# Two spare decay tiles in SBUF beside three PSUM banks in a selective-scan and expert kernel

## The chip, the cores and the metric

The kernel runs on one core of one Trainium2 chip. The metric is the device time of one execution in microseconds (us). The time shown is the median of 3 runs; beside it stands one further execution that the profiler recorded.

A core has five engines that run their own instruction streams and meet at semaphores: TensorE (PE, with its weight loads shown as PEld), VectorE (DVE), ScalarE (ACT), GpSimd (POOL) and SyncE (SP, which here issues nearly all transfers). The on-chip memories are SBUF and PSUM; PSUM is used in eight banks of 128 x 512 floats.

## The reference

The input is 2 sequences of 4096 tokens of 256 floats. One layer is a selective scan with two branches, added to the input, and then a layer of 8 experts of which each token uses 2, added again:

```
xz = hn @ in_proj.T;  x, z = split(xz);  x = silu(causal_conv(x))       # 512 channels
for each branch r in (1, 2):
    dt, B, C = split(x @ xr_proj.T);  delta = softplus(dt @ dtr_proj.T + bias)
    dA = exp(delta * A);  dBu = delta * x * B                           # 512 channels x 16 states
    h[t] = dA[t] * h[t-1] + dBu[t];  y_r[t] = sum over states of h[t] * C[t]
    y_r = (y_r + D_r * x) * silu(z)
x1 = x_in + (y_1 - y_2) @ out_proj.T
out = x1 + t + sum over the 2 chosen experts of weight * (gelu(t' @ W1 + b1) @ W2 + b2)
```

Here hn and t are layer norms of the residual stream, and t' is t normalised again. All is float32.

## The kernel before

The tokens are cut into chunks of T = 512; the two sequences alternate, so that there are NCH = 16 chunks. A loop runs over pairs of chunks. In a chunk the 512 channels x 2 branches x 16 states form 16,384 recurrences of 512 steps. They are laid out as 128 tiles of 128 partitions by 512 steps, tile i being number jj = i % 4 of unit un = i // 4; a chunk has 32 units of four tiles.

For one unit these steps follow each other, on different engines:

- SP spreads delta and delta * x over the partitions (`spread_group`, L1225, for four units at a time, into `rep`, two buffers).
- ACT makes the decays, dA = exp(delta * A), one instruction for a tile (`decay`, L711, the activation in L722).
- DVE or POOL multiplies delta * x by B for the four tiles into `ring` in SBUF. On DVE (`b_product`, L892, L899) the row of B comes from a PSUM bank that PE has filled; on POOL (`b_product`, L1105, L1114) it is read from `BC` in SBUF. 14 of the 32 units are done on DVE and 18 on POOL.
- DVE runs the four scans (`scans`, L903, L916), tiles 0 and 1, then other work, then tiles 2 and 3. A scan reads the decay and the product and writes the states over the product.
- ACT copies the last state of the four tiles (`keep_last`, L704), for which it waits for the unit's last scan.
- POOL multiplies the states by C in two halves of two tiles (`c_product`, L1117, L1126); the first half waits for the unit's second scan and the second for its fourth.
- PE sums over the states into `ybank` (`nsum`, L447, L455), two units later.

Between these, unit by unit and written out in the program, stands everything else. A chunk's expert layer is carried out while the next chunk is scanned: each expert takes four units, with the first matrix in two (`first_pe`, L473), the bias-add out of the bank (`first_act`, L729) and the gelu (L735) on ACT, and the second matrix in two (`second_pe`, L482), whose result DVE adds to `acc` (L944). The gelu is followed by a load of ACT's table for Exp, and preceded by one for Gelu. The conv, layer norm, routing and projections have their own units. In the units of the conv ACT copies a block of x and scales it (`x_act`, L656), DVE adds the other taps (`conv_dve`, L873, L878 and L881), and frees the bank for PE. Each engine works through its list in order: an instruction that waits holds up all behind it on that engine.

The decays lie in three PSUM banks, `dA[0]` to `dA[2]`, used in turn (`DA_BANK`, L43; tiles 126 and 127 begin the turn anew). The other five banks are `bank`, four that all matmuls share, and `ybank`. A decay waits until the last scan that read its bank is done. ACT issues in unit un the decays of tiles 4 un + 3 to 4 un + 6, that is the fourth of this unit and the first three of the next, then `keep_last`, and then the unit's other work. So the fourth tile's decay of a unit stands behind the other work that ACT has in the unit before.

Of the kernel before, what the change touches and what calls it, by code (L numbers as in the profile page):

```python
# [7 lines left out]
ALU = mybir.AluOpType  # L8
ACT = mybir.ActivationFunctionType

P = 128
# [28 lines left out]
ON_POOL = [un for un in range(UNITS) if un not in ON_DVE]  # L40
NBANK = 4
DBANKS = 3
DA_BANK = [i % DBANKS for i in range(TILES - 2)] + [0, 1]  # L43
LN_EPS = 1e-5
RMS_EPS = 1e-6
N_FRONT, N_WEIGHTS = 3, 15
# [18 lines left out]
SCAN0 = NG * UG  # L65
NSUM0 = RING
CARRIED = FFN_AT // UE
KEPT0 = UNITS


# [90 lines left out]
def mamba_moe_kernel(nc, x_d, win_d, convw_d, convb_d, wx_d, dtw_d, dtb_d, alog_d, dskip_d, wout_d,  # L161
# [5 lines left out]
    with ExitStack() as ctx:  # L167
# [66 lines left out]
        w2_tail = ring[:].rearrange("p a b -> p (a b)")[:, 0:(E + 2) * HB * DM].rearrange("p (e h) -> p e h", e=E + 2)  # L234

        dA = [ctx.enter_context(nc.psum_tensor(f"dA{i}", [P, T], F32)) for i in range(DBANKS)]
        bank = [ctx.enter_context(nc.psum_tensor(f"bank{i}", [P, T], F32)) for i in range(NBANK)]
        ybank = ctx.enter_context(nc.psum_tensor("ybank", [P, T], F32))

# [386 lines left out]
        def _(act):  # L626
# [84 lines left out]
            def decay(c, first, count):  # L711

                for i in range(first, first + count):
                    un, jj = divmod(i, N4)
                    a = decay_column(un, jj)
                    if jj == 0:
                        rep_ready(act, c, un)
                    before = i - 1
                    while DA_BANK[before] != DA_BANK[i]:
                        before -= 1  # L720
                    act.wait_ge(scan_done, SCAN0 + TILES * c + before + 1)
                    act.activation(dA[DA_BANK[i]][:, :], rep[:, un // UG % 2, jj, 0, :], ACT.Exp,  # L722
                                   scale=Asc[:, a:a + 1]).then_inc(dA_done, 1)

            def first_act(name, g, ph):
# [69 lines left out]
            with act.Fori(0, NCH // 2) as cc:  # L795
                for k in range(2):
                    c = 2 * cc + k
                    ph = loop_phase(c)
                    chain = Chain(act, act_step, pre_steps + c * ACT_STEPS)
                    for un in range(UNITS):  # L800
                        pu, nxt, nun = UNITS * k + un, c + (un + 1) // UNITS, (un + 1) % UNITS
                        decay(c, NG * un + DBANKS, NG - DBANKS)
                        decay(nxt, NG * nun, DBANKS)
                        keep_last(cc, pu)
                        if un - 1 in DT_AT:
                            q, br = DT_AT[un - 1]
                            delta_act(NB * (c if q else c + 1), q, br, ph)
                        if un in DT_AT:
                            q, br = DT_AT[un]
                            n = NB * (c if q else c + 1) + q  # L810
                            dt_act(q, br, ph, chain, (rep_in[br], 16 * N4 * N4 * n))
                        if un == XLN_AT:
                            xln_act(c + 1)
                        if un == YBAR_AT:
                            ybar_act(c)
                        if un == T_AT:
                            t_act(ph)
                        if un == TOP_AT:
                            gate_act(c)
                        if un == ACC_AT:  # L820
                            acc_act(c)
                        if un == CT_AT:
                            ct_act(c, ph)
                        ffn_act(un, ph)
                        if un in Z_AT:
                            b = 2 * Z_AT.index(un)
                            z_act((b, b + 1), ph)
                        if un == ZSILU_AT:
                            zsilu_act(ph)
                        if un == HN_AT:  # L830
                            hn_act(ph)
                        if un in X_AT:
                            b = X_AT.index(un)
                            x_act(c + 1, 1 - k, b, ph, chain, *([ph.freed(("x", b - 2))] if b >= 2 else []))
                        if un == SILU_AT:
                            silu_act(1 - k, ph)
                        if un == XP_AT:
                            xp_act(1 - k, ph)
                    assert chain.n == ACT_STEPS, chain.n
# [22 lines left out]
        def _(dve):  # L862
# [40 lines left out]
            def scans(cc, pu, jjs, ph):  # L903
                k, un = divmod(pu, UNITS)
                c = 2 * cc + k
                if jjs[0] == 0:
                    if un in ON_DVE:
                        if un:
                            ph.wait_freed(dve, ("bt", un))
                    else:  # L910
                        dve.wait_ge(b_pool, len(ON_POOL) * c + ON_POOL.index(un) + 1)
                for jj in jjs:
                    i = NG * un + jj
                    s = states(pu, jj)[:, 0, :]
                    dve.wait_ge(dA_done, TILES * c + i + 1)
                    dve.tensor_tensor_scan(s, dA[DA_BANK[i]][:, :], s, h[:, k, i:i + 1], ALU.mult,  # L916
                                           ALU.add).then_inc(scan_done, 1)

            def gated(c, k, q, chain):
# [469 lines left out]
```

## Time and profile before

| | |
|---|---|
| median of 3 runs | 4405.99 us (4399.65 to 4410.66) |
| the profiled execution | 4403.42 us, its span 4401.6 us |
| busy share of the span | PE 86%, DVE 84%, POOL 82%, ACT 70%, PEld 43% |
| mean granted TensorE clock | 0.905 of full speed |
| DVE: scans (L916) | 2048, in 2485.1 us |
| DVE: B products (L899) | 225, in 509.0 us |
| POOL: C products (L1126) and B products (L1114) | 2218.3 us and 1310.2 us |
| ACT: decays (L722) | 2051, in 1364.5 us |

The span is the time from the first to the last instruction recorded. Busy time counts neither waits nor register, branch and semaphore instructions. In the lists of groups, "idle before" is the time that the engine stood still just ahead of these instructions, and the names behind "<-" say what ended it. In the timeline, neighbouring instructions of one kind are merged ("x3"), and the idle time in brackets is that ahead of the first.

### The profile page before, as it was taken

What the parts mean: (1) busy time and instruction counts of PE and PEld (TensorE: products, weight loads), DVE (VectorE), ACT (ScalarE), POOL (GpSimd) and SP (SyncE); (2) the same over time, 40 slices, a digit from 0 to 9 for tenths busy, and PEclk for the clock granted to TensorE, in tenths of its full rate; (3) what the DMA queues carried; (4) which work ended last, traced back from release to release, by engine and by line L of the source; (5) the groups of instructions that cost most, each with busy time, mean ns of one, the idle gap of its engine ahead of it and who ended that gap; (6) DMA issues with size and microseconds to landing.
All of it is one profiled execution on the core that took longest, in us unless ns stands there. A gap on an engine that the chain in (4) does not pass through costs nothing.

```text
span 4401.6 us, 54242 instructions
## 1 busy us (share of the span) xinstructions
PE 3777.9 (86%) x13386; PEld 1900.8 (43%) x13386; DVE 3716.9 (84%) x4111; ACT 3082.9 (70%) x4793; POOL 3628.4 (82%) x1676
## 2 busy tenths in 40 slices
PE   5888888888888888888888888888888988888989
PEld 2444444444434434444444444344343444434456
DVE  6798988979889898988989898898988889898851
ACT  4777767677677767777677776777777776777753
POOL 4888888988888888888889888898888888888840
PEclk8899998989899889989889998998989988898999
DMA  5354444535445363453635444453544545354450
GB/s 144 101 131 110 120 116 120 140 101 136 106 107 144 103 153 101 116 130 97 150 105 139 103 111 123 124 139 104 133 108 115 124 113 143 101 128 118 105 174 5
DMA packets 210633, 521.88 MB, mean 119 GB/s; under 512 B 45914, under 2 KB 73186, under 8 KB 210116
## 3 DMA queue, kind: packets, MB, share of 16 engines
q1 hardware_dynamic: 209860, 516.58, 46.2%
q8 instruction: 130, 2.13, 0.2%
q14 instruction: 259, 2.12, 0.2%
q10 hardware_dynamic: 384, 1.05, 0.1%
HBM read 235.26 MB, written 11.67 MB: 56 GB/s over the span
## 4 chain that ended last, share of the span: by engine, by line
PE 45%; DVE 21%; issue 18%; ACT 11%; SPq 2%; DMA 1%; DVEq 1%; POOL 0%; ACTq 0%; POOLq 0%
PE bank L482 13%; PE bank L473 13%; DVE ring L916 11%; PE ybank L455 5%; PE bank L517 3%; PE bank L427 2%; PE bank L419 2%; DVE bank L878 2%; ACT dA L722 2%; DVE ring L899 2%; SPq L1234 2%; DVE acc L944 2%; ACT g L735 1%; PE bank L436 1%; PE bank L465 1%
## 5 line engine op out<-in xcount | busy, mean ns | idle before, releaser
L916 DVE TENSOR_TENSOR_SCAN ring<-dA,h,ring 128x512 f32<-128x512 f32 x2048 | 2485.1, 1265 | 461.3 <-ACT dA L722 437.8
L1126 POOL TENSOR_TENSOR ring<-ring,BC 128x1024 f32<-128x1024 f32 x1024 | 2218.3, 2183 | 518.0 <-DVE ring L916 517.8
L722 ACT ACTIVATE dA<-rep,Asc 128x512 f32<-128x512 f32 x2051 | 1364.5, 686 | 640.1 <-DVE ring L916 595.7
L1114 POOL TENSOR_TENSOR ring<-rep,BC 128x2048 f32<-128x2048 f32 x289 | 1310.2, 4534 | 66.4 <-DMA BC<-bc_rows 49.6
L482 PE MATMUL bank<-w2b,g 128*128 128x256 f32 x4128 | 1111.8, 430 | 161.7 <-ACT g L735 67.2
L473 PE MATMUL bank<-tT,w1b 128*128 128x512 f32 x2064 | 1041.5, 646 | 115.7 <-DVE u L881 57.7
L482 PEld LDWEIGHTS bank<-w2b,g 128*128 128x128 f32 x4128 | 879.2, 218 | 494.2 <-issue 261.4
L473 PEld LDWEIGHTS bank<-tT,w1b 128*128 128x128 f32 x2064 | 392.6, 203 | 745.9 <-issue 612.7
L455 PE MATMUL ybank<-ring,sel 128*32 128x512 f32 x4096 | 612.3, 645 | 101.3 <-DVE zs L925 61.7
L729 ACT ACTIVATE g<-bank,b 128x512 f32<-128x512 f32 x532 | 353.9, 683 | 383.6 <-PE bank L473 382.3
L899 DVE TENSOR_TENSOR ring<-rep,bank 128x2048 f32<-128x2048 f32 x225 | 509.0, 2262 | 10.6 <-DMA rep<-dd 10.6
L944 DVE SCALAR_TENSOR_TENSOR acc<-bank,comb,acc 128x256 f32<-128x256 f32 x552 | 236.5, 470 | 122.7 <-PE bank L482 119.0
L455 PEld LDWEIGHTS ybank<-ring,sel 128*32 128x32 f32 x4096 | 89.1, 110 | 449.5 <-issue 292.3
L465 PE MATMUL bank<-dbl,bsel 32*128 32x512 f32 x450 | 256.9, 651 | 29.0 <-ACT g L729 12.4
L735 ACT ACTIVATE g<-g 128x2048 f32<-128x2048 f32 x133 | 254.1, 1911 | 1.8
L444 PE MATMUL bank<-dbl,dtw 32*128 32x512 f32 x260 | 151.7, 668 | 58.5 <-ACT g L729 57.7
L419 PE MATMUL bank<-hnT,win 128*128 128x512 f32 x272 | 148.5, 676 | 46.5 <-DVE u L881 45.6
L735 ACT ACT_TABLE_LOAD x130 | 166.8, 1283 | 8.6 <-ACT g L729 2.8
L745 ACT ACT_TABLE_LOAD x128 | 164.2, 1283 | 2.3
L465 PEld LDWEIGHTS bank<-dbl,bsel 32*128 32x128 f32 x450 | 66.9, 185 | 210.8 <-issue 139.2
L517 PE MATMUL bank<-wout,zs 128*128 128x256 f32 x544 | 141.7, 419 | 1.6 <-DVE zs L925 1.6
L517 PEld LDWEIGHTS bank<-wout,zs 128*128 128x128 f32 x544 | 111.7, 211 | 48.5 <-issue 28.5
(124 smaller groups left out, 2461.0 us busy)
## 6 DMA issues: line engine op xcount, KB each, us to landing
rep<-dd SPq DMA_DIRECT2D x2056, 128.0 KB, 2.3
BC<-bc_rows SPq DMA_DIRECT2D x268, 256.0 KB, 7.4
w1b<-in_w SPq DMA_DIRECT2D x129, 512.0 KB, 4.1
w2b<-in_w SPq DMA_DIRECT2D x129, 512.0 KB, 3.5
xln<-in_x SPq DMA_DIRECT2D x18, 512.0 KB, 5.9
out<-acc SPq DMA_DIRECT2D x18, 512.0 KB, 5.7
x<-in_x SPq DMA_DIRECT2D x17, 512.0 KB, 6.7
ring<-in_w SPq DMA_DIRECT2D x10, 512.0 KB, 10.7
```

The source lines that it names most:

```text
L455: ins = pe.matmul(ybank[D32 * jj:D32 * (jj + 1), :], sel[:, br, :], products(pu, jj)[:, 0, :], start=(br == 0 and ng == 0), stop=(br == BR ...
L465: ph.full(pe.matmul(ph.tile(("bt", un))[:, :], bsel[rows, ng, :], dbl[rows, k, :], start=True, stop=True), ("bt", un))
L473: ins = pe.matmul(ph.tile(name)[:, :], w1b[:, k, tok(hb)], tT[:, k, :], start=(k == 0), stop=(k == KD - 1))
L482: ins = pe.matmul(ph.tile(name)[:, i * DM:(i + 1) * DM], g[:, hb, tok(2 * name[-1] + i)], w2b[:, hb * DM:(hb + 1) * DM], start=(hb == 0), ...
L517: ins = pe.matmul(ph.tile(("out", s))[:, i * DM:(i + 1) * DM], zs[:, b, tok(2 * s + i)], wout[:, b, :], start=(b == 0), stop=(b == NB - 1))
L722: act.activation(dA[DA_BANK[i]][:, :], rep[:, un // UG % 2, jj, 0, :], ACT.Exp, scale=Asc[:, a:a + 1]).then_inc(dA_done, 1)
L729: ph.free(act.activation(g[:, hb, :], ph.tile(name)[:, :], ACT.Identity, bias=b1[:, e, hb:hb + 1]), name)
L735: act.activation(g[:, :, :], g[:, :, :], ACT.Gelu).then_inc(g_done, 1)
L899: ins = dve.tensor_tensor(states(pu, 0, N4), rep[:, un // UG % 2, :, 1, :], brow_tile, ALU.mult)
L916: dve.tensor_tensor_scan(s, dA[DA_BANK[i]][:, :], s, h[:, k, i:i + 1], ALU.mult, ALU.add).then_inc(scan_done, 1)
L1114: pool.tensor_tensor(states(pu, 0, N4), rep[:, un // UG % 2, :, 1, :], row, ALU.mult).then_inc(b_pool, 1)
L1126: pool.tensor_tensor(products(pu, 2 * half, 2), states(pu, 2 * half, 2), row, ALU.mult).then_inc(hc_done, 1)
```

## The change

Two more tiles for decays, `dA[3]` and `dA[4]`, are allocated in SBUF. `AHEAD` names ten units; at the end of a unit's decays ACT issues one or two more than before. The fourteen tiles so issued early go to the spares: `decay_slots` gives each tile its place, 3 or 4 for these, and the three banks in turn for the other 114. In ten cases the early tile is the fourth of the next unit (tiles 7, 23, 27, 31, 43, 51, 55, 59, 91, 123), in four it is also the first of the unit after that (28, 44, 60, 92). A decay waits for the scan that read its place before, or, where that lies further back than seven tiles, for the scan seven tiles before. The scan reads the decay from its new place. The special turn for tiles 126 and 127 is gone, as 114 is a multiple of three. No other instruction is added, removed or moved.

```diff
-DA_BANK = [i % DBANKS for i in range(TILES - 2)] + [0, 1]
+SPARES = 2
+AHEAD = {0: 1, 4: 1, 5: 2, 6: 1, 9: 2, 11: 1, 12: 1, 13: 2, 21: 2, 29: 1}
...
+def decay_slots():
+
+    spare = {NG * (un + 2) - 1 + n: DBANKS + n for un, ahead in AHEAD.items() for n in range(ahead)}
+    assert (TILES - len(spare)) % DBANKS == 0
+    slots, turn = [], 0
+    for i in range(TILES):
+        slots.append(spare[i] if i in spare else turn % DBANKS)
+        turn += i not in spare
+    return slots
+
+
+DA_SLOT = decay_slots()
...
         dA = [ctx.enter_context(nc.psum_tensor(f"dA{i}", [P, T], F32)) for i in range(DBANKS)]
+        dA += [sb(f"dA_spare{i}", [P, T]) for i in range(SPARES)]
...
                     before = i - 1
-                    while DA_BANK[before] != DA_BANK[i]:
+                    while DA_SLOT[before % TILES] != DA_SLOT[i] and before > i - DBANKS - 2 * SPARES:
                         before -= 1
                     act.wait_ge(scan_done, SCAN0 + TILES * c + before + 1)
-                    act.activation(dA[DA_BANK[i]][:, :], rep[:, un // UG % 2, jj, 0, :], ACT.Exp,
+                    act.activation(dA[DA_SLOT[i]][:, :], rep[:, un // UG % 2, jj, 0, :], ACT.Exp,
...
                     for un in range(UNITS):
-                        pu, nxt, nun = UNITS * k + un, c + (un + 1) // UNITS, (un + 1) % UNITS
-                        decay(c, NG * un + DBANKS, NG - DBANKS)
-                        decay(nxt, NG * nun, DBANKS)
+                        pu = UNITS * k + un
+                        first = NG * un + DBANKS + AHEAD.get(un - 1, 0)
+                        end = NG * (un + 1) + DBANKS + AHEAD.get(un, 0)
+                        decay(c, first, min(end, TILES) - first)
+                        decay(c + 1, 0, max(end - TILES, 0))
                         keep_last(cc, pu)
...
-                    dve.tensor_tensor_scan(s, dA[DA_BANK[i]][:, :], s, h[:, k, i:i + 1], ALU.mult,
+                    dve.tensor_tensor_scan(s, dA[DA_SLOT[i]][:, :], s, h[:, k, i:i + 1], ALU.mult,
```

## Rows read from the trace of the kernel before

**Rows 1.** Busy time by engine, second chunk: stretch, length, busy us (instructions), clock, DMA.
```profile
326.80:585.80 259.00, 224.14 (x802) 111.50 (x800) 229.38 (x250) 189.13 (x297) 226.88 (x104) 0.91 0.48 122
```

**Rows 2.** Chain that ended last, shares of the span by engine.
```profile
PE 45%; DVE 21%; issue 18%; ACT 11%; SPq 2%; DMA 1%; DVEq 1%; POOL 0%; ACTq 0%; POOLq 0%
```

**Rows 3.** Groups: count, then busy us, mean ns, idle us before, releaser.
```profile
L916 DVE TENSOR_TENSOR_SCAN ring<-dA,h,ring 128x512 f32<-128x512 f32 x2048 | 2485.1, 1265 | 461.3 <-ACT dA L722 437.8
L1126 POOL TENSOR_TENSOR ring<-ring,BC 128x1024 f32<-128x1024 f32 x1024 | 2218.3, 2183 | 518.0 <-DVE ring L916 517.8
L722 ACT ACTIVATE dA<-rep,Asc 128x512 f32<-128x512 f32 x2051 | 1364.5, 686 | 640.1 <-DVE ring L916 595.7
L1114 POOL TENSOR_TENSOR ring<-rep,BC 128x2048 f32<-128x2048 f32 x289 | 1310.2, 4534 | 66.4 <-DMA BC<-bc_rows 49.6
```

**Rows 4.** Timeline, second chunk, scans behind a decay: start, us, engine, idle before.
```profile
372.45 1.28 DVE L916 TENSOR_TENSOR_SCAN ring<-dA,h,ring 128x512 f32<-128x512 f32 x1 [3.25 <-ACT dA L722]
...
382.91 1.28 DVE L916 TENSOR_TENSOR_SCAN ring<-dA,h,ring 128x512 f32<-128x512 f32 x1 [3.45 <-ACT dA L722]
...
392.28 3.63 DVE L916 TENSOR_TENSOR_SCAN ring<-dA,h,ring 128x512 f32<-128x512 f32 x3 [1.59 <-ACT dA L722]
...
418.68 1.28 DVE L916 TENSOR_TENSOR_SCAN ring<-dA,h,ring 128x512 f32<-128x512 f32 x1 [2.19 <-ACT dA L722]
...
434.58 1.28 DVE L916 TENSOR_TENSOR_SCAN ring<-dA,h,ring 128x512 f32<-128x512 f32 x1 [0.99 <-ACT dA L722]
...
443.95 1.28 DVE L916 TENSOR_TENSOR_SCAN ring<-dA,h,ring 128x512 f32<-128x512 f32 x1 [2.33 <-ACT dA L722]
...
456.40 3.63 DVE L916 TENSOR_TENSOR_SCAN ring<-dA,h,ring 128x512 f32<-128x512 f32 x3 [3.84 <-ACT dA L722]
...
516.44 1.28 DVE L916 TENSOR_TENSOR_SCAN ring<-dA,h,ring 128x512 f32<-128x512 f32 x1 [2.72 <-ACT dA L722]
...
571.99 1.28 DVE L916 TENSOR_TENSOR_SCAN ring<-dA,h,ring 128x512 f32<-128x512 f32 x1 [1.59 <-ACT dA L722]
```

**Rows 5.** Timeline, second chunk, unit 9: bias-add out of a matmul bank.
```profile
411.01 0.69 ACT L729 ACTIVATE g<-bank,b 128x512 f32<-128x512 f32 x1 [0.68 <-PE bank L473]
```

**Rows 6.** Line L980 alone: count, shortest, median and longest in ns.
```profile
L980 DVE TENSOR_TENSOR eq<-iota,i x17: 224/2225/2233, 142.5 to 4282.0; 128x64 f32<-128x64 f32 x17
```

**Rows 7.** Timeline, second chunk, POOL and DVE around L980.
```profile
400.25 4.32 POOL L1126 TENSOR_TENSOR ring<-ring,BC 128x1024 f32<-128x1024 f32 x2
...
402.45 2.21 DVE L980 TENSOR_TENSOR eq<-iota,i 128x64 f32<-128x64 f32 x1
```

**Rows 8.** Timeline, second chunk, POOL's operations ahead of the scans of rows 4.
```profile
369.25 0.20 POOL L1135 TENSOR_TENSOR rs<-mv,rs 128x4 f32<-128x4 f32 x1
...
378.36 2.18 POOL L1126 TENSOR_TENSOR ring<-ring,BC 128x1024 f32<-128x1024 f32 x1 [1.98 <-DVE ring L916]
...
386.41 4.55 POOL L1114 TENSOR_TENSOR ring<-rep,BC 128x2048 f32<-128x2048 f32 x1
...
431.49 4.53 POOL L1114 TENSOR_TENSOR ring<-rep,BC 128x2048 f32<-128x2048 f32 x1
...
440.26 4.51 POOL L1114 TENSOR_TENSOR ring<-rep,BC 128x2048 f32<-128x2048 f32 x1
...
449.02 4.51 POOL L1114 TENSOR_TENSOR ring<-rep,BC 128x2048 f32<-128x2048 f32 x1
...
505.61 10.74 POOL L1126 TENSOR_TENSOR ring<-ring,BC 128x1024 f32<-128x1024 f32 x5
...
565.44 6.44 POOL L1126 TENSOR_TENSOR ring<-ring,BC 128x1024 f32<-128x1024 f32 x3
```

**Rows 9.** Timeline, second chunk, around tile 28's scan and behind the conv.
```profile
384.27 2.19 POOL L1126 TENSOR_TENSOR ring<-ring,BC 128x1024 f32<-128x1024 f32 x1 [3.73 <-DVE ring L916]
...
386.29 2.45 DVE L916 TENSOR_TENSOR_SCAN ring<-dA,h,ring 128x512 f32<-128x512 f32 x2
...
438.14 1.98 PE L473 MATMUL bank<-tT,w1b 128*128 128x512 f32 x4 [0.84 <-DVE u L881]
```

## The prediction

> **What bounds the kernel now.** I read the views from the whole to the place. First the busy time of one chunk, the second one, 259.00 us long: VectorE (DVE) works 229.38 us of it, GpSimd (POOL) 226.88, TensorE (PE) 224.14 by its modelled ends, ScalarE (ACT) 189.13 [rows 1]. No engine is full; three are near 87%. Then the chain that ended last: PE 45%, DVE 21%, "issue" 18%, ACT 11% [rows 2]. So the end is set by hand-overs between engines, mostly by matmuls, and an idle microsecond of DVE is not by itself a microsecond of the end. Then the costliest groups: 2048 scans of 1265 ns stand idle for 461.3 us, and 437.8 of these end with a decay of ACT; a decay takes 686 ns, POOL's C product of two tiles 2183 ns and its B product of four 4534 ns; POOL idles 517.8 us for scans [rows 3]. Last the single waits of that chunk: nine scans, each of a unit's fourth tile, waited 3.25, 3.45, 1.59, 2.19, 0.99, 2.33, 3.84, 2.72 and 1.59 us for their decay, 21.95 us together [rows 4]. In order they are tiles 23, 27, 31, 43, 51, 55, 59, 91 and 123. The reader sees in each row the scan's start and, in brackets, the idle time ahead of it: the start less the bracket is when DVE was ready (tile 27: 382.91 - 3.45 = 379.46).
>
> **What is removed.** These nine tiles are among the fourteen that get a spare. Their decays are issued a unit earlier, ahead of ACT's long work (gelu, its table loads, the conv's copies), so all nine waits for ACT go: 21.95 us a chunk, 351 us in 16 chunks, if nothing takes their place. The fourteen decays cost nothing new: 14 x 0.686 us stand earlier on ACT's queue and are missing later. Behind them are the carry copy, the dt step and the bias-add out of the matmul bank (L729), for which PE waits; at tile 43's unit that bias-add waited 0.68 us for PE anyway [rows 5], so one extra decay is covered there and the second is not. No DMA moves: the rep transfers wait for the first decay of a group, and none of those changes its place by more than one decay. That ACT now writes SBUF: no such Exp is in the trace; the nearest rows are 0.69 us for L729, which writes SBUF, and 0.686 us for the decay [rows 3, 5]. I take the same, and a tenth either way is 1 us of ACT a chunk.
>
> **What is added: the scan's second SBUF operand.** Until now a scan read the decay in PSUM and the product in SBUF; for fourteen tiles it reads both in SBUF, while POOL works in SBUF too. The trace has one large-enough test of this, L980, a 128x64 DVE operation on two SBUF operands: 224 ns at best, 2225 ns at the median of 17 [rows 6]. In this chunk it starts at 402.45, as the second of two C products begins (400.25 + 4.32/2 = 402.41), and ends at 404.66, 0.09 after that product's end at 404.57 [rows 7]. It sat out the whole POOL operation. So I take it that each spare scan waits for the end of the POOL operation in flight. The bounds are zero (only L980 behaves so) and that full rest; I take the rest, since the row is of the same engine, same operands. That the scan itself runs in 1265 ns from SBUF is not shown either; a tenth more or less would be 14 x 0.13 = 1.8 us a chunk.
>
> Now site by site, POOL's operation in flight when DVE was ready [rows 8]. Tile 23: POOL is in its short operations, 0.20. Tile 27: the C product that began at 378.36 ends at 380.54, 1.08 after 379.46. Tile 31: B product to 390.96, ready at 390.69, 0.27. Tile 43: by the pattern of tile 27, 1.08. Tile 51: B product 431.49 to 436.02, ready 433.59, 2.43. Tile 55: B product 440.26 to 444.77, ready 441.62, 3.15. Tile 59: 449.02 to 453.53, ready 452.56, 0.97. Tile 91: five C products in a row of 2.15 each, the fourth ends at 514.20, ready 513.72, 0.48. Tile 123: three in a row to 571.88, ready 570.40, 1.48. Together 11.14: half of the removed wait comes back as a wait for POOL. Net on DVE: 21.95 - 11.14 = 10.81 us a chunk. At tile 51 it is a loss, 2.43 against 0.99.
>
> The four tiles that are a unit's first (28, 44, 60, 92) have no wait now, so there the spare can only cost. Tile 28: scan at 386.29, POOL's C product before it ends at 386.46 and its B product starts at 386.41 [rows 8, 9]. If DVE is first it waits 0.17; if POOL is, 386.41 + 4.55 - 386.29 = 4.67. I take the first, as the scan's start is 0.12 ahead.
>
> Whether POOL is held in turn, its next product waiting while the scan runs, is bounded by 0 and 1.27 us a site: in rows 7 POOL's products are not longer beside L980, but that reads only 64 columns. I take the full hold. On this the Trainium skill has a rule ("SBUF — State Buffer", Who interferes with whom): the shared pair of ports is an exclusive lock for the whole instruction, and a VectorE instruction with two SBUF inputs contends with a GpSimd one that reads SBUF. By that rule the hold is full; by the row alone it could be zero, and the sum below would then be about 2 us a chunk better.
>
> **What of it lies on the path.** Tiles 23 to 31: the matmuls and ACT's work set the end here, and DVE running ahead only ends in a wait for the next matmul. What is left is that ACT, after the gelu and after the Silu, has one decay less to issue: 2 x 0.69 = 1.4 us gained. Tile 43: two less, one of them given back ahead of the bias-add: 0.7 gained. Tiles 51 and 55: behind these scans stand the conv steps of DVE, and a matmul waited 0.84 us for the conv's result at 438.14 [rows 9], so the conv is on the path. Scan 51 moves from 434.58 to 436.02, 1.44 later, and holds up POOL's next products by 1.3; the B product then ends at about 446.05 and scan 55 starts there and not at 443.95, 2.1 later. Tile 59 gives this back (ready 454.7, POOL's B product to about 456.1, before 456.40), and tile 60 falls in a C product of 2.18 that POOL would not have been in before: I leave the stretch 1.7 us late, bounds 0 (no hold of POOL) and 2.1. Tile 91: gain 2.72 - 0.48 = 2.2, of which tile 92 behind a C product gives back all or nothing; I take half, 1.1. Tile 123: 0.1. Sum: -1.4 - 0.7 + 1.7 - 1.1 - 0.1 = -1.6 us a chunk, -26 us in 16. The profiled execution took 4403.4 us (span 4401.6); 4403.4 - 26 = 4377.8, and as the median of the runs shown is 2.6 above it, 4380.
>
> **Rivals.**
> A: DVE sets the pace after all, so that its net comes through: 10.81 less some 1.1 for each of the four first tiles, 6.4 us a chunk, 102 us: 4304; with nothing lost at those four, 173 us: 4233. For it speaks the size of the 437.8 us; against it that DVE has 21% of the chain and PE 45% [rows 2].
> B, slower: at tiles 28 and 44 POOL's B product takes the port first. The place is the scan right behind DVE's own B product; the price is 4.67 us each, against gains just before of 3.45 - 1.08 = 2.37 and 1.11; it decides as soon as the scan comes 0.12 us later than in rows 8 and 9. Then these two stretches turn from -2.1 into (4.67 - 2.37) + (4.67 - 1.11) = +5.9, the sum into +6.4 a chunk, +102: 4508 with both lost; with tile 28 alone +2.3 + 1.4 over my sum, about 4440. Against it: the 0.12, and that matmul waits can swallow part.
> C: the waits move and nothing comes of it. DVE arrives sooner at the next unit's first tile and waits there for a decay or a matmul, since ACT's own pace is set by PE. Then 4406, within 5 us. For it speaks rows 2; against it that ACT has fewer decays to issue right after its long work.
>
> **How the numbers follow.** My forecast 0.42, own range 4345 to 4405 (with no hold of POOL, and with tile 92 lost). A 0.15, B 0.28, C 0.15. Holding 8 in 10 means going into A to 4300 and into B to 4465, and leaving out A's lower and B's upper end. A measurement tells about 0.3%, 13 us, from no change. Faster by more: 0.32 of my 0.42, all of A, 0.01 of C, 0.48. Within: 0.08 of mine and 0.12 of C, 0.20. Slower: the rest, 0.32.
>
> **What would show it.** In the profile of the changed kernel the idle time of the scans behind ACT should fall from 437.8 to about 100 us, and scans that read a spare should last 1.27 us plus their wait, up to 4 us at tiles 51 and 55, their group's mean near 2.1. If they last 1.27 us throughout, the port step is wrong. C products behind a spare scan should show up to 1.3 us more; if not, the hold of POOL is wrong. Scans of tiles 28 and 44 near 6 us would be rival B. Should the waits be gone, the scans short and the time still the same, the path lies with PE and ACT alone. The prediction is wrong if the time falls below 4345 or rises past 4405.

## The result, and the profile after

The changed kernel takes 4339.91 us (median of 4 runs, 4339.26 to 4345.22); four runs of the kernel before beside it took 4407.17 (4399.65 to 4410.66). The ratio is 0.9853, with a 95% interval of 0.9839 to 0.9867: 67 us faster, where 26 were forecast. The profiled execution has a span of 4338.3 us against 4401.6, at a mean granted clock of 0.902 against 0.905.

First the busy times of the profile after, and then its chain that ended last, by engine (answers to [rows 2]):

```profile
PE 3778.1 (87%) x13386; PEld 1895.7 (44%) x13386; DVE 3953.8 (91%) x4111; ACT 3068.4 (71%) x4793; POOL 3777.5 (87%) x1676
...
PE 34%; DVE 29%; issue 20%; ACT 10%; SPq 2%; POOL 2%; DMA 1%; DVEq 1%; ACTq 0%; POOLq 0%
```

DVE's busy time stood at 3716.9 us before and POOL's at 3628.4. So DVE is busy 236.9 us more, though it has the same 4111 instructions. Its time that is not busy, span less busy, fell from 684.7 to 384.5, by 300.2. The difference of the two, 63.3 us, is the fall of the span. On the chain PE gave up eleven points and DVE took eight.

The groups of the profile after that answer to [rows 3] (line, engine, operation, tiles, shapes, count, then busy us, mean ns, idle us before and its releaser):

```profile
L1144 POOL TENSOR_TENSOR ring<-ring,BC 128x1024 f32<-128x1024 f32 x1024 | 2301.1, 2267 | 301.6 <-DVE ring L934 300.3
L934 DVE TENSOR_TENSOR_SCAN ring<-dA,h,ring 128x512 f32<-128x512 f32 x1824 | 2207.2, 1264 | 112.6 <-ACT dA L738 80.2
L1132 POOL TENSOR_TENSOR ring<-rep,BC 128x2048 f32<-128x2048 f32 x289 | 1355.1, 4689 | 71.9 <-DMA BC<-bc_rows 48.7
L934 DVE TENSOR_TENSOR_SCAN ring<-dA_spare,h,ring 128x512 f32<-128x512 f32 x224 | 535.5, 2396 | 0.0
L738 ACT ACTIVATE dA_spare<-rep,Asc 128x512 f32<-128x512 f32 x224 | 152.8, 710 | 28.7 <-DVE ring L934 28.7
```

Three things are to be seen. The scans' wait for ACT is 80.2 us instead of 437.8, and the 224 scans with a spare never wait ahead of their start (0.0). Those scans take 2396 ns on average where the others take 1264. And POOL's operations have grown, the C product from 2183 to 2267 ns and the B product from 4534 to 4689: the 149 us by which POOL's busy time rose come to 0.67 for each spare scan.

What such a long scan is shows in the third chunk at tile 51 (timeline: start, us, engine and line):

```profile
681.00 4.54 POOL L1132 TENSOR_TENSOR ring<-rep,BC 128x2048 f32<-128x2048 f32 x1
682.53 4.09 DVE L934 TENSOR_TENSOR_SCAN ring<-dA_spare,h,ring 128x512 f32<-128x512 f32 x1
685.50 3.09 POOL L1144 TENSOR_TENSOR ring<-ring,BC 128x1024 f32<-128x1024 f32 x1
686.54 1.52 DVE L896 SCALAR_TENSOR_TENSOR bank<-xpad,convw,bank 128x512 f32<-128x512 f32 x2
```

The scan starts 1.53 us into a B product, which ends at 685.54; the scan ends at 686.62, 1.08 later. POOL's C product behind it takes 3.09 and not 2.18: it was held 0.91 us. At tile 44, where rival B expected a loss, DVE came first:

```profile
671.15 1.27 DVE L934 TENSOR_TENSOR_SCAN ring<-dA_spare,h,ring 128x512 f32<-128x512 f32 x1
...
671.27 5.50 POOL L1132 TENSOR_TENSOR ring<-rep,BC 128x2048 f32<-128x2048 f32 x1
```

The scan's 1.27 us are free of any wait, and the B product that starts 0.12 us behind it takes 5.50 instead of 4.54.

The forecast of these waits, tile by tile, against the profile after (us a chunk beyond a scan's own 1.26, mean of the 14 inner chunks; a dash stands for a first tile whose wait had no number in the forecast's sum):

| tile | 23 | 27 | 28 | 31 | 43 | 44 | 51 | 55 | 59 | 60 | 91 | 92 | 123 |
|---|---|---|---|---|---|---|---|---|---|---|---|---|---|
| forecast | 0.20 | 1.08 | 0.17 | 0.27 | 1.08 | - | 2.43 | 3.15 | 0.97 | - | 0.48 | - | 1.48 |
| measured | 0.00 | 0.98 | 0.92 | 0.80 | 0.99 | 0.01 | 2.67 | 2.73 | 1.16 | 1.87 | 0.40 | 1.84 | 1.42 |

The nine tiles of [rows 4] come to 11.15 against 11.14 forecast. The four first tiles cost 4.64 besides, and tile 7 another 0.10. Tile 28's mean hides two values: its scan waits 0.01 us in the second, fourth and so on of the chunks and 1.83 in the others, where a C product starts just ahead of it.

Now the path. The starts of the scans, each against its chunk's start, after less before, mean over the same 14 chunks, show where the gain arises (us, cumulative, at the first scan of the unit):

| unit | 3 | 5 | 9 | 10 | 11 | 13 | 21 | 24 | 29 | 31 |
|---|---|---|---|---|---|---|---|---|---|---|
| after less before | +0.06 | +0.75 | -2.57 | -2.68 | -4.07 | -3.29 | -3.29 | -4.06 | -4.04 | -4.31 |

The largest piece, units 5 to 9, holds something that the prediction doesn't speak of: the logits of the routing, 16 short matmuls behind ACT's transposed activations (`tT`). First the kernel before, then the kernel after, both in the third chunk: the timeline's row, with the idle time ahead in brackets, and the window around it (stretch, length, busy us of PE, PEld, DVE, ACT and POOL, granted clock, DMA share, GB/s).

```profile
657.15 3.57 PE L534 MATMUL bank<-gate,tT 128*128 128x8 f32 x16 [3.23 <-ACT tT L761]
...
657.10:660.80 3.70, 3.65 (x17) 3.66 (x18) 2.96 (x4) 2.55 (x6) 3.70 (x2) 0.50 0.00 0
```

```profile
649.44 1.95 PE L550 MATMUL bank<-gate,tT 128*128 128x8 f32 x16 [2.05 <-ACT tT L777]
...
649.40:651.40 2.00, 1.96 (x17) 1.97 (x18) 2.00 (x3) 1.67 (x3) 2.00 (x1) 0.99 0.00 0
```

In this chunk the same matmuls ran at half the clock (1.2 GHz) after an idle time of 3.23 us, and at the full one (2.4 GHz) after 2.05. They took 3.45 to 3.58 us in 14 of their 17 rounds before, and 1.92 to 2.22 in 16 of 17 after. The difference of medians over the 16 rounds of the loop, 3.57 less 2.03, is 1.5 us a chunk. The idle time just ahead does not decide this alone: 11 of the 14 long rounds before had only 2.13 to 2.34 us of it, while ten of the short rounds after had 1.90 to 2.16 and five about 0.5.

How ACT comes to `tT` earlier shows in its own timeline, third chunk, first before and then after (the copies and the dt step between are left out):

```profile
638.60 1.91 ACT L735 ACTIVATE g<-g 128x2048 f32<-128x2048 f32 x1
...
641.82 2.73 ACT L722 ACTIVATE dA<-rep,Asc 128x512 f32<-128x512 f32 x4
...
651.20 2.73 ACT L722 ACTIVATE dA<-rep,Asc 128x512 f32<-128x512 f32 x4
...
655.77 1.25 ACT L761 ACTIVATE tT<-bank,nw 128x512 f32<-128x512 f32 x2
```

```profile
632.52 1.91 ACT L751 ACTIVATE g<-g 128x2048 f32<-128x2048 f32 x1
...
635.74 1.30 ACT L738 ACTIVATE dA<-rep,Asc 128x512 f32<-128x512 f32 x2
636.98 0.71 ACT L738 ACTIVATE dA_spare<-rep,Asc 128x512 f32<-128x512 f32 x1
...
644.30 1.91 ACT L738 ACTIVATE dA<-rep,Asc 128x512 f32<-128x512 f32 x3
...
648.06 1.25 ACT L777 ACTIVATE tT<-bank,nw 128x512 f32<-128x512 f32 x2
```

From the gelu's start to that of `tT` it is 17.17 us before and 15.54 after, 1.63 less: six decays stand between instead of eight. It is the same in all 16 chunks, to 0.02 us.

The chunks don't gain alike. The windows of the second and third chunk of the kernel after, columns as before (the second answers to [rows 1]):

```profile
320.30:580.00 259.70, 227.33 (x804) 112.20 (x800) 241.25 (x249) 187.59 (x295) 236.25 (x104) 0.90 0.49 122
580.00:832.10 252.10, 221.53 (x798) 111.92 (x800) 245.00 (x248) 186.10 (x292) 234.27 (x104) 0.91 0.49 122
```

The second chunk took 259.00 us before and is 0.7 longer now, the third took 259.70 and is 7.6 shorter. Over the inner chunks the second, fourth and so on became 1.2 us shorter on average, the third, fifth and so on 6.2.

### The profile page after: what moved, and what is told of

It reads as the page before. It is cut to its first block, busy times and chain, and to the rows that moved or that the text cites. A ratio compares the mean times of both kernels' runs of the same rounds, so it can differ in the third digit from the quotient of the medians.

```text
span 4338.3 us, 54162 instructions
## 1 busy us (share of the span) xinstructions
PE 3778.1 (87%) x13386; PEld 1895.7 (44%) x13386; DVE 3953.8 (91%) x4111; ACT 3068.4 (71%) x4793; POOL 3777.5 (87%) x1676
## 3 DMA queue, kind: packets, MB, share of 16 engines
q8 instruction: 130, 2.13, 0.2%
## 4 chain that ended last, share of the span: by engine, by line
PE 34%; DVE 29%; issue 20%; ACT 10%; SPq 2%; POOL 2%; DMA 1%; DVEq 1%; ACTq 0%; POOLq 0%
DVE ring L934 19%; PE bank L489 10%; PE bank L498 10%; PE ybank L471 4%; PE bank L533 3%; DVE ring L917 3%; PE bank L443 3%; DVE acc L962 2%; SPq L1252 2%; DVE bank L896 2%; ACT dA L738 2%; POOL ring L1144 1%; PE bank L481 1%; DVE bank L907 1%; ACT g L751 1%
## 5 line engine op out<-in xcount | busy, mean ns | idle before, releaser
L1144 POOL TENSOR_TENSOR ring<-ring,BC 128x1024 f32<-128x1024 f32 x1024 | 2301.1, 2267 | 301.6 <-DVE ring L934 300.3
L934 DVE TENSOR_TENSOR_SCAN ring<-dA,h,ring 128x512 f32<-128x512 f32 x1824 | 2207.2, 1264 | 112.6 <-ACT dA L738 80.2
L738 ACT ACTIVATE dA<-rep,Asc 128x512 f32<-128x512 f32 x1827 | 1216.0, 686 | 665.3 <-DVE ring L934 642.8
L1132 POOL TENSOR_TENSOR ring<-rep,BC 128x2048 f32<-128x2048 f32 x289 | 1355.1, 4689 | 71.9 <-DMA BC<-bc_rows 48.7
L498 PE MATMUL bank<-w2b,g 128*128 128x256 f32 x4128 | 1125.7, 434 | 167.6 <-ACT g L751 73.6
L498 PEld LDWEIGHTS bank<-w2b,g 128*128 128x128 f32 x4128 | 890.1, 221 | 497.6 <-issue 232.7
L934 DVE TENSOR_TENSOR_SCAN ring<-dA_spare,h,ring 128x512 f32<-128x512 f32 x224 | 535.5, 2396 | 0.0
L738 ACT ACTIVATE dA_spare<-rep,Asc 128x512 f32<-128x512 f32 x224 | 152.8, 710 | 28.7 <-DVE ring L934 28.7
```

The lines of the kernel that those rows point to most:

```text
L498: ins = pe.matmul(ph.tile(name)[:, i * DM:(i + 1) * DM], g[:, hb, tok(2 * name[-1] + i)], w2b[:, hb * DM:(hb + 1) * DM], start=(hb == 0), ...
L738: act.activation(dA[DA_SLOT[i]][:, :], rep[:, un // UG % 2, jj, 0, :], ACT.Exp, scale=Asc[:, a:a + 1]).then_inc(dA_done, 1)
L934: dve.tensor_tensor_scan(s, dA[DA_SLOT[i]][:, :], s, h[:, k, i:i + 1], ALU.mult, ALU.add).then_inc(scan_done, 1)
L1132: pool.tensor_tensor(states(pu, 0, N4), rep[:, un // UG % 2, :, 1, :], row, ALU.mult).then_inc(b_pool, 1)
L1144: pool.tensor_tensor(products(pu, 2 * half, 2), states(pu, 2 * half, 2), row, ALU.mult).then_inc(hc_done, 1)
```

## The experiments

The theory after the result: the early issue removes the waits for ACT, the place in SBUF gives half of that back as waits for POOL's operations, and the end gains more than forecast in part because PE no longer runs the logits at the low clock. Its rivals: that the place costs nothing by itself and the waits for POOL are hidden; that DVE's idle time, not PE's clock, is what shortened units 5 to 9; that the tiles whose scans wait longest pay all the same.

### The place alone

```diff
-                        first = NG * un + DBANKS + AHEAD.get(un - 1, 0)
-                        end = NG * (un + 1) + DBANKS + AHEAD.get(un, 0)
+                        first = NG * un + DBANKS
+                        end = NG * (un + 1) + DBANKS
```

> The fourteen decays lie in the spares, but are issued in the order of the kernel before, so that only the place is changed. Theory P (a scan with two SBUF operands waits for POOL's operation in flight): the fourth tiles still wait for ACT, so POOL is mostly done by then, except at tiles 51 and 55, and the waits at the first tiles 28, 60 and 92 come on top: 5 to 7 us of longer scans a chunk, and the time between 4430 and 4510 us. Rival N (the place costs nothing by itself, the longer scans of the changed kernel only stand where DVE would have waited anyway): 4400 to 4412 us, the spare scans at 1.27 us.

Measured: 4467.3 us (4462.24 to 4473.82), ratio 1.0145 (1.0124 to 1.0166), 63 us slower than before. The group of the spare scans in this kernel:

```profile
L934 DVE TENSOR_TENSOR_SCAN ring<-dA_spare,h,ring 128x512 f32<-128x512 f32 x224 | 359.3, 1610 | 366.4 <-ACT dA_spare L738 366.4
```

They wait for ACT as before (366.4 us), and are 345 ns longer than a scan out of PSUM besides, 77 us for 224. The place costs by itself. The waits are not where they had been expected: the four first tiles last only 0.05 us a chunk too long here, and tiles 23, 31 and 51 make up most of it (0.92, 1.79 and 0.82). The early issue, which is all that parts this kernel from the changed one, is worth 4467 less 4340, 127 us, of which the place takes 63.

### Tiles 28, 60 and 92 back in the banks

```diff
-AHEAD = {0: 1, 4: 1, 5: 2, 6: 1, 9: 2, 11: 1, 12: 1, 13: 2, 21: 2, 29: 1}
+AHEAD = {0: 1, 4: 1, 5: 1, 6: 1, 9: 2, 11: 1, 12: 1, 13: 1, 21: 1, 29: 1}
```

> Eleven tiles: the first tiles 28, 60 and 92 go back to the banks; 44 stays, whose scan did not wait. Theory P: their scans' waits for POOL, 0.92 + 1.87 + 1.84 = 4.63 us a chunk, go and nothing comes back, as these tiles had no wait for their decay before: DVE is on the path there, so that half to all of 74 us comes through, 4266 to 4305 us. Rival E (the early issue of the first tile is worth its price, because after the gelu ACT has one decay less): waits for ACT come back at these units, and the time is 4340 to 4380 us. Rival M (PE and ACT set the pace, DVE's waits do not count): within 10 us of 4340.

Measured: 4311.87 us (4304.75 to 4319.29), ratio 0.9785 (0.9762 to 0.9808), 28 us under the changed kernel. The three scans had lasted 4.63 us a chunk too long, 74 us in 16 chunks, so well under half of that was on the path, and the time lies between the expected ranges. From unit 21 to 24 the gain is 2.13 us instead of 0.77: tile 92 gave back 1.4 of tile 91's 2.1. Around tile 28 no gain came: units 3 to 10 give 1.9 instead of 2.7, and the logits take 2.9 us at the median of the loop's rounds, not 2.0.

### Tiles 51, 55 and 60 back in the banks

```diff
-AHEAD = {0: 1, 4: 1, 5: 2, 6: 1, 9: 2, 11: 1, 12: 1, 13: 2, 21: 2, 29: 1}
+AHEAD = {0: 1, 4: 1, 5: 2, 6: 1, 9: 2, 13: 1, 21: 2, 29: 1}
```

> Eleven tiles: of the stretch 51 to 60 only tile 59 keeps its spare; 51, 55 and 60 go back. The forecast's step: the stretch with its waits behind POOL's B products is a loss, up to 1.7 us a chunk, so the time falls to about 4313 to 4330 us. What the two traces show in place of that step: the stretch as a whole neither gains nor loses (0.1 us a chunk), so 4335 to 4345 us. Rival: early issue gains there more than the port takes, and the time rises by 10 to 60 us as the waits of 1.46 and 2.33 us for ACT come back.

Measured: 4312.53 us (4308.84 to 4315.74), ratio 0.9793 (0.9776 to 0.9811), 27 us under the changed kernel, 1.7 a chunk. Up to unit 11 the gain is the same in both (4.00 and 4.07). From unit 11 to 21 this kernel gains 1.14 us, where the changed one loses 0.78: these three tiles cost 1.9 there, and tile 59 alone gains. The reading that the stretch has nothing to give, as it neither gains nor loses in the changed kernel, missed. The waits for POOL of these three are on the path, as the prediction had it from the conv behind them; the conv itself was not tried apart.

### Eight and nine tiles

The first kernel leaves out tiles 7, 28, 51, 55, 60 and 92, the second puts 28 in again.

```diff
-AHEAD = {0: 1, 4: 1, 5: 2, 6: 1, 9: 2, 11: 1, 12: 1, 13: 2, 21: 2, 29: 1}
+AHEAD = {4: 1, 5: 1, 6: 1, 9: 2, 13: 1, 21: 1, 29: 1}
```

> Eight tiles: 23, 27, 31, 43, 44, 59, 91 and 123. Those without a wait before (28, 60, 92), those behind POOL's B products (51, 55) and tile 7, after which the chunk was no earlier, go back to the banks. Theory P: what the port took there comes back, the sum of the two runs before it: 4250 to 4300 us. Rival M: 4330 to 4350 us. Rival E: over 4350 us.

Measured: 4303.78 us (4298.84 to 4314.16), ratio 0.9779 (0.9758 to 0.98). The two sets of tiles gave back 28 and 27 us each by itself; together, and with tile 7, they give 36 and not 55, and the time is just above the expected range. Units 3 to 9 gain only 2.2, and the logits are at 3.0 us. So tile 28 was left in (with nine spares 119 tiles remain for the three banks, so their turn begins anew at each chunk's first tile and the assertion goes):

```diff
-AHEAD = {0: 1, 4: 1, 5: 2, 6: 1, 9: 2, 11: 1, 12: 1, 13: 2, 21: 2, 29: 1}
+AHEAD = {4: 1, 5: 2, 6: 1, 9: 2, 13: 1, 21: 1, 29: 1}
...
-    assert (TILES - len(spare)) % DBANKS == 0
```

> Nine tiles: 23, 27, 28, 31, 43, 44, 59, 91 and 123, that is the eight with 28 added, whose early issue goes with the short logits stage (2.1 us in the changed kernel, 2.9 with eight and with 28, 60 and 92 taken out). Theory clock (28 is worth its wait of 0.92 us for POOL): between units 3 and 9 the gain of the change, -2.6 to -3.3, instead of -2.2, and 4280 to 4300 us. Rival port (a first tile can only cost): 4305 to 4320 us.

Measured: 4280.33 us (4279.15 to 4288.28), ratio 0.9721 (0.9702 to 0.974): 120 us under the kernel before and 60 under the changed one, the lowest median of the study with all of the work done. Tile 28 pays: units 3 to 9 gain 3.5. The logits' group, first with eight tiles and then with nine:

```profile
L550 PE MATMUL bank<-gate,tT 128*128 128x8 f32 x272 | 48.8, 317 | 40.2 <-ACT tT L777 40.2
```

```profile
L549 PE MATMUL bank<-gate,tT 128*128 128x8 f32 x272 | 38.4, 277 | 31.1 <-ACT tT L776 31.1
...
L933 DVE TENSOR_TENSOR_SCAN ring<-dA_spare,h,ring 128x512 f32<-128x512 f32 x144 | 287.4, 1996 | 0.0
...
PE 38%; DVE 26%; issue 19%; ACT 10%; SPq 4%; DMA 2%; DVEq 1%; POOL 1%; ACTq 0%; POOLq 0%
```

With tile 28 in a spare, PE's idle time ahead of the logits falls from 40.2 to 31.1 us and the logits themselves from 48.8 to 38.4. The spare scans of the nine last 1996 ns, not 2396, and the chain goes part of the way back to PE. Tile 28 costs its scan 0.8 us behind POOL and still pays. Its early decay is one less on ACT ahead of `tT`: from the gelu's start to `tT` it is 16.15 us with eight tiles and 15.53 with nine, in every chunk. From unit 3 to 10 the nine gain 1.1 us a chunk more than the eight (2.5 against 1.4), and these 0.6 on ACT are over half of that; the rest goes with the faster matmuls, which no run parts from the tile.

### Five tiles in a row

```diff
-AHEAD = {0: 1, 4: 1, 5: 2, 6: 1, 9: 2, 11: 1, 12: 1, 13: 2, 21: 2, 29: 1}
+AHEAD = {4: 1, 5: 2, 6: 1, 9: 1}
```

> Tiles 23, 27, 28, 31 and 43 alone, all others in the banks, issued as in the kernel before. The forecast's terms for them: -1.4 and -0.7, 2.1 us a chunk: 4372 us. What the trace of the changed kernel shows between units 3 and 11, -4.1 us a chunk (ACT 1.6 and 1.4, the logits matmuls at the higher clock 1.5): 4335 to 4350 us, nearly all of the change's gain from five of its tiles, and the logits in 2.0 to 2.3 us instead of 3.57. Rival (the gain is spread over all fourteen): 4375 to 4395 us.

Measured: 4327.34 us (4319.94 to 4334.15), ratio 0.9823 (0.9802 to 0.9844). Tiles 23, 27, 28, 31 and 43 alone do at least as much as all fourteen: the other nine, together, gave nothing. The stretch from unit 3 to 11 gains 4.2 us here and 4.1 in the changed kernel.

### PE kept at work ahead of the logits, in the kernel before

Two rounds of sums with zero weights are added into `ybank`; they change no value, and in the loop they touch neither ACT, DVE nor POOL.

```diff
+            def zero_sums(n):
+                for _ in range(n):
+                    for jj in range(N4):
+                        pe.matmul(ybank[D32 * jj:D32 * (jj + 1), :], zero[:, :], win[:, 0, 0:T],
+                                  start=False, stop=False)
...
+                            zero_sums(2)
```

> The kernel before, with two more sums of zero weights by PE into ybank ahead of the logits matmuls (16 matmuls of 32 x 512 columns, some 2.1 us a chunk in the 2.2 to 3.2 us in which PE stood idle there); nothing else is changed. Theory clock: PE is not idle before the logits, which then take about 1.95 us as in the changed kernel instead of 3.57, and as all behind waits for them, 1.5 us a chunk come through: 4378 to 4390 us. Rival 1 (the short logits come from another cause): they stay at 3.57 us and the time within 8 us of 4405. Rival 2 (the logits get short but are not on the path): logits 1.95, time within 8 us of 4405.

Measured: 4377.79 us (4373.99 to 4378.63), ratio 0.9941 (0.9922 to 0.9961). Work was added, and 22.5 us went. First the group of the kernel before, then those of this one:

```profile
L534 PE MATMUL bank<-gate,tT 128*128 128x8 f32 x272 | 57.6, 350 | 41.7 <-ACT tT L761 41.7
```

```profile
L542 PE MATMUL bank<-gate,tT 128*128 128x8 f32 x272 | 33.2, 257 | 15.6 <-ACT tT L770 15.6
L465 PE MATMUL ybank<-win,zero 128*32 128x512 f32 x256 | 30.4, 592 | 0.0
...
654.60:656.60 2.00, 1.97 (x17) 1.98 (x18) 2.00 (x3) 1.33 (x3) 2.00 (x1) 1.00 0.00 0
```

The 256 added matmuls take 30.4 us out of PE's idle time; the logits fall by 24.4 us, at a granted clock of 1.00 in the window of the third chunk. The gain arises where it should: against the kernel before, the scans of a chunk are 0.0 us earlier at unit 5, 1.8 at unit 9 and still 1.8 at unit 31 (mean of the 14 inner chunks, profiled executions). So the low clock at this one place was on the path of the kernel before, and cost about 1.4 us a chunk. That all of the gain in units 5 to 9 is DVE's falls with it: here nothing of DVE's or ACT's order is touched.

### POOL's products shortened, in both kernels

The C products work on 64 of 512 steps; the rest of that product is left out. First in the changed kernel, then in the one before.

```diff
-                    pool.tensor_tensor(products(pu, 2 * half, 2), states(pu, 2 * half, 2), row,
+                    pool.tensor_tensor(products(pu, 2 * half, 2)[:, :, 0:64], states(pu, 2 * half, 2)[:, :, 0:64],
+                                       row[:, :, 0:64],
```

> The changed kernel with POOL's C products cut to 64 of their 512 columns (the rest of the product is left out); the B products stay whole. Theory P (a scan with two SBUF operands waits for the POOL operation in flight): where a C product was in flight (tiles 27, 43, 60, 91, 92, 123) the spare scans fall to 1.3 to 1.6 us, where a B product was (tiles 51, 55) they still wait up to 4.5 us, so the longest spare scan stays above 2.5 us. Rival (the longer scan comes from reading SBUF, or from ACT writing there, not from POOL): the spare scans stay at a mean near 2.4 us.

> The kernel before with the same cut: C products on 64 of 512 columns. It says what the early decays bring once POOL is half empty. If DVE's waits for POOL and POOL's hold were what ate the gain, the pair differs by clearly more than 67 us, 100 to 200; if PE and ACT set the limit, by 50 to 80.

Measured, one run each: 4247.28 us and 4398.48. First the changed kernel with the cut, the line of the spare scans (shortest, median and longest in ns, first and last start) and POOL's C products; then the scans of the kernel before with the cut:

```profile
L934 DVE TENSOR_TENSOR_SCAN ring<-dA_spare,h,ring x224: 1254/1262/4177, 76.5 to 4069.3; 128x512 f32<-128x512 f32 x112
...
L1144 POOL TENSOR_TENSOR ring<-ring,BC 128x128 f32<-128x128 f32 x1024 | 474.7, 465 | 1964.9 <-DVE ring L934 1964.7
```

```profile
L916 DVE TENSOR_TENSOR_SCAN ring<-dA,h,ring 128x512 f32<-128x512 f32 x2048 | 2487.2, 1267 | 483.2 <-ACT dA L722 457.5 <-issue 20.8 <-DVE acc L992 4.5
```

In the kernel before, C products of a fifth of the length (436 ns for 2183) change nothing: 4398.48 beside 4399.15, and the waits for ACT stand (457.5). In the changed kernel the same line with whole C products reads 1257/2406/4328: the median falls to 1262 ns, a scan without any wait, and only those scans stay long that meet a B product, which is uncut (28, 44 and 92 at 2.7 to 2.8 us over, 51 at 0.6). They are not all the tiles that had been expected to stay long: at 55 nothing is left, while at 28 and 44 a B product now comes first, the order that rival B feared. So the operand in SBUF costs the scan itself nothing, and the wait is for POOL's operation in flight. With short C products the change is worth 151 us, with whole ones 67: POOL's products take back more than half. That is the waits together with whatever else full C products delay once DVE is earlier; the two were not parted.

### Eleven tiles

The nine, and tiles 11 and 71, which had waits for ACT in some chunks.

```diff
-AHEAD = {0: 1, 4: 1, 5: 2, 6: 1, 9: 2, 11: 1, 12: 1, 13: 2, 21: 2, 29: 1}
+AHEAD = {1: 1, 4: 1, 5: 2, 6: 1, 9: 2, 13: 1, 16: 1, 21: 1, 29: 1}
...
-    assert (TILES - len(spare)) % DBANKS == 0
```

> The nine tiles and 11 and 71, two fourth tiles that still wait for ACT in the run of nine, 0.55 and 1.11 us. The rule drawn so far is that a fourth tile gains if its wait for ACT is longer than what POOL has in flight. At tile 71 POOL has a C product in flight, some 1 us; so little is left: 4265 to 4285 us. If either costs more than it brings: 4285 to 4300 us.

Measured: 4288.7 us (4275.05 to 4293.97), ratio 0.9757 (0.9736 to 0.9778). The interval touches that of the nine, and the profiled execution, 4275.05, is below any of theirs. Which of the two is faster stays open.

## Why the prediction was right and wrong

The direction was right, and most of the working on DVE and POOL. The size was not: 26 us forecast, 67 measured, below the likeliest case's own range of 4345 to 4405 and inside the whole one.

**The waits removed.** Right: 437.8 us behind ACT became 80.2, where about 100 were expected, and no spare scan waits ahead of its start.

**The price of a decay in SBUF.** It was taken at nothing. It is 710 against 686 ns, 24 ns for each of 224, or 0.3 us of ACT a chunk. The Trainium skill ("ScalarE: Activation LUTs", Step-by-step: what each stage is for) has ACT writing PSUM faster than SBUF; the two groups agree.

**The wait for POOL's operation.** The mechanism was right, from the one line L980 in [rows 6], and the cut C products showed its cause. That the sums agree so closely, 11.15 us a chunk against 11.14, is luck: single tiles are off by up to 0.53, in both directions. The rule of the Trainium skill ("SBUF — State Buffer", Who interferes with whom) that one engine holds the ports for a whole instruction agrees with both sides of it: the scan of 4.09 us and the C product of 3.09.

**The hold of POOL.** Taken in full, 1.27; a C product that comes to stand behind a scan is held 0.9 us (3.09 for 2.18), as it starts when the scan is already under way. Over all spare scans POOL grew by 0.67 each, about the middle of the bounds of 0 and 1.27.

**Rival B.** It did not come: at tile 44 DVE is first by 0.12 us, as in [rows 8, 9] at tile 28. Tile 28's own wait is 0.92 on average and not 0.17, far from 4.67; the chunk in which it was read is one of those where it waits 0.01.

**What lies on the path.** Here the steps failed, and term by term the measured sum is -4.3 us a chunk at unit 31 against -1.6:

| term | forecast | measured | what the runs showed |
|---|---|---|---|
| tiles 23 to 31 (units 3 to 9) | -1.4 | -2.6 | ACT's part was nearly right (1.6), the clock was not seen |
| tile 43 (units 9 to 11) | -0.7 | -1.5 | DVE's net came through whole |
| tiles 51 to 60 (units 11 to 21) | +1.7 | +0.8 | tile 59 gains 1.1 |
| tiles 91 and 92 (units 21 to 24) | -1.1 | -0.8 | tile 92 gives back 1.4 of 2.1 |
| tile 123 (units 24 to 31) | -0.1 | -0.3 | |

The first term failed at the sentence that DVE running ahead "only ends in a wait for the next matmul", leaving two decays of ACT. ACT's `tT` does come 1.63 us earlier against the gelu before it, where 1.4 was worked out. But the term took the next matmuls' duration as fixed, and the 16 matmuls behind `tT` took 1.95 us in the third chunk instead of 3.57. The zero sums show that this second part is worth 22.5 us by itself in the kernel before. What keeps the clock up there in the changed kernel is not settled in full. With PE's idle time filled by the zero sums the logits take 1.95 to 2.07 us in every round of the loop; but with cut C products in the kernel before, the same idle time of 3.2 us is followed by 3.57 us of logits in eleven rounds and by 1.95 in four, so what PE did before that counts too. Nor is the clock higher over the whole program (0.902 against 0.905): in the third chunk 16 matmuls of the second matrix, some 15 us ahead of the logits, took 3.71 us before and 5.20 after. What helped is where the low stretches fall. The two parts, 1.6 and 1.5, are about the 3.3 from unit 5 to 9; ahead of them 0.7 was lost from unit 3 to 5, where the kernel with nine tiles loses 0.2, and why stays open.

At tile 43 the term of 0.7 was worked out from ACT's queue. DVE's own account in the prediction, 2.19 - 1.08 = 1.11, would have been nearer: from unit 10 to 11 each of the kernels with tile 43 issued early gains 1.4, with 44 or without. There DVE did set the pace, as rival A has it for the whole chunk; at tile 91, worked out from DVE's account, 2.2 was forecast and 2.1 came once tile 92 was out of the way.

For tiles 51 to 60 the sign was right and the size was not, as tile 59's gain was put too low. The forecast let tile 59 give back what 51 and 55 cost and was left with 1.7 us late. The runs show a cost of 1.9 for 51, 55 and 60 from unit 11 to 21, and a gain of 1.1 by tile 59. That taking the three back returned 1.7 us a chunk, the forecast's own number, is chance: the forecast's 1.7 had tile 59 in it.

Of the 2.7 us a chunk that the forecast was short, about 1.2 thus lie in units 3 to 9, 0.8 at tile 43 and 0.9 at tiles 51 to 60; the two other terms nearly cancel. The clock is the largest single piece, and not the whole. The ends of the forecast's own range were rounded outward besides: with the stretch of tiles 51 to 60 not late at all, 4380 becomes 4353, and with tile 92's gain lost 4398.

**Where it was read.** All timeline rows are from the second chunk. It is one of the few that gained nothing: 259.00 us before, 259.70 after, while the third fell by 7.6. The waits of that chunk are not the mean either: tile 59 waited 3.84 there and 4.23 on average, and tile 7, which has a spare too, waited 0.00 in the second, fourth and so on, but 1.3 to 2.5 in every other from the third on. So 351 us, 16 times the second chunk's sum, was short: over all chunks the nine tiles waited 364 us, and tile 7 another 15. Why every other chunk gains less is not settled by that: the two kinds part by 5 us in the changed kernel, and still by 3.6 with nine tiles, where tile 7 is in a bank. No run here shows it.

## What to carry to other kernels

When a wait is moved off one engine, follow the idle time that it leaves or takes on PE too, with the granted clock of the matmuls behind it: here the clock of 16 small matmuls was worth 1.5 us a chunk, about as much as the two decays taken off ACT. A scan with its second operand in SBUF too waited here for whatever GpSimd operation was in flight, and lasted up to 4.3 us instead of 1.26. So the place paid where the wait removed was longer than that operation's rest (tile 59), or where the early issue freed another engine (tile 28), and cost elsewhere (51, 55, 60 and 92); choose the sites one by one and take the losers out. Read the same waits in two neighbouring chunks before a sum is multiplied by the number of chunks.

## What the runs showed that was not expected

- 16 matmuls of 128x8 took 3.57 us at a granted clock of 0.50 and 1.95 at 0.99, in one chunk after 3.23 and 2.05 us of idle time, though the length of that time alone does not part the two; filling the idle time with 30.4 us of zero-weight matmuls in all made the kernel before 22.5 us faster.
- A scan of 512 steps takes the same time with its decay in SBUF as in PSUM, 1262 ns at the median where no long operation of POOL is in the way, against 1265.
- POOL's C products, busy 2218 us of 4402 in the kernel before, can be cut to 446 without a change of the end (4398.48 against 4399.15), though POOL is busy for 82% of the span there.
- Fourteen sites gave less than nine of them (4339.91 against 4280.33), and five gave as much.
